# First attention of an audio tower: logarithm and exponential for square root, values by transfers, fills by GpSimd

## The chip, the cores and the metric

One core of one Trainium2 chip. The metric is the device time of one launch in microseconds (us). The engines are TensorE (PE; its weight loads are PEld), VectorE (DVE), ScalarE (ACT), GpSimd (POOL) and SyncE (SP), which here only issues transfers.

## The reference, cut to what matters

A tower of a tokenizer, two attentions and two feed-forward parts over 16 batch rows of 255 tokens with 64 features in float32. The change touches the first attention (8 heads of 8 features), whose scores are weakened by a distance:

```python
scores = einsum('bhqd,bhkd->bhqk', q, k) / sqrt(dk)
p_ = softmax(where(mask, scores, -1e+32)) * mask
distcum = cumsum(p_, axis=-1)
disttotal = p_.sum(-1, keepdims=True)
pos = abs(idx[:, None] - idx[None, :])
dist = sqrt(clip((disttotal - distcum) * pos, 0.0))
total_effect = clip(exp(dist * gamma), 1e-05, 100000.0)     # gamma = -softplus(gammas)
scores = where(mask, scores * total_effect, -1e+32)
p = softmax(scores)
out = einsum('bhqk,bhkd->bhqd', p, v)
```

## The kernel before, in words

The program is a row of blocks; at the end of each all engines meet. A prologue loads the weights (SP, semaphore `loaded`), fills buffers and prepares biases. A front block makes tokens, the convolution, and q, k and v of all 16 batch rows. The first attention follows (lines 605 to 861), then the other parts, which the change doesn't touch.

In the attention each of the 128 partitions holds one of 8 heads by one of 16 queries. A batch row has 16 groups of queries (j), and group j needs 16(j+1) keys; all groups stand packed in 2176 columns (`PACKED`). `S` holds scores, `Ex` the first exponentials and, shifted by one column as `Y`, the distances and effects; `Z` the weakened scores, `S2` the second exponentials, laid wide, `PT` their transposes, `Vm` the values with columns of ones, 128 columns for each head and half of the keys. Two buffers (u = 0, 1) of most tiles alternate.

Each engine runs its own hand-written order of steps through `pipeline`: a few steps written out, a hardware loop, and a few more written out. A turn, below, is one such step and handles one batch row. The engines meet by semaphores (`Signal`) alone, and each does its work strictly in the order of its `step` function. For batch row b:

- TensorE: `scores(b+1)` of PSUM banks 0 and 1 (L655), `weighted_values(b-2)` (L681), `scores(b+1)` of banks 2 to 4, `transposes(b-1)` of two thirds (L666), `projection(b-2)`, the last third of `transposes(b-1)`. The last third goes to the PSUM banks that the first third used, and waits until ScalarE has copied that one.
- ScalarE: `roots(b)` (L729, 16 instructions with Sqrt and a scale of each partition), `exponentials(b+1)` (L719, 16, bank by bank as VectorE's maxima come), `shifted_exponentials(b-1)` (L741, 16), `effects(b)` (L735, two halves of Y), `values(b-1)` (L751, two copies of V into Vm), `probabilities(b-1)` (L760, three copies from PSUM to PT). Tables are loaded where the function changes sets: ahead of the roots and ahead of the exponentials.
- VectorE: `scaled_scores(b-1)` (L827, and 16 minima L832), `masked_scores(b+1)` (L803, bank by bank, 16), `heads_outputs(b-2)` (L840, L842), `later_sums(b+1)` (the scan L812, small ones, the product with the distance L819), `added(b-2)`.
- SP: eight transfers of queries into the block-diagonal `Qd` for each row (L640), once the scores of two rows before are made.

The prologue's fills: VectorE `causal` (256 columns), `Qd` (4096), `Vm` (4352) and four of ones, before it waits for the weights; GpSimd `S2` (3072). SP loads the `tables` (distance, reset) in the front block; VectorE waits for them at L789.

Of the kernel before, what the change touches and what calls it, by code (L numbers as in the profile page):

```python
# [6 lines left out]
P = 128  # L7
B = 16
# [5 lines left out]
D = 64  # L14
H = 8
DK = D // H
# [10 lines left out]
STEPS_TO_ABS = 19  # L27
# [79 lines left out]
def build(nc, x_chunks, weights, packed_tables, out):  # L107
    cols, _ = weight_columns()
    top = ExitStack()
    with top:  # L110
# [129 lines left out]
        w_vector, w_scalar, w_tensor = sem("w_vector"), sem("w_scalar"), sem("w_tensor")  # L240
        with nc.Block() as block:
# [4 lines left out]
            @block.gpsimd  # L246
            def _(pool):
                nc.gpsimd.memset(S2[:], 0.0)

            @block.vector  # L250
            def _(dve):
# [5 lines left out]
                v.memset(causal[:], 0.0)  # L257
                v.memset(Qd[:], 0.0)
                st.link(v.memset(Vm[:], 0.0))
                for u in range(2):  # L260
                    for kb in range(2):
                        at = kb * H * P
                        ones = Vm[:, u, at + D:at + D + H * (P + DK)].rearrange("p (h s) -> p h s", h=H)[:, :, 0:DK]
                        last = v.memset(ones, 1.0)
                st.step(last)
# [93 lines left out]
        with ExitStack() as ctx:  # L359
# [68 lines left out]
            with nc.Block() as block:  # L428
# [105 lines left out]
                def _(pool):  # L534
# [13 lines left out]
                    pipeline(pool, step, AHEAD, BEHIND)  # L548

# [55 lines left out]
        with ExitStack() as ctx:  # L605
# [11 lines left out]
            q_landed = [sem(f"q_landed{u}") for u in range(2)]  # L617
            NB = len(BANKS)
# [3 lines left out]
            v_ready, y_ready1 = Signal("vm_ready"), Signal("dist_ready")  # L622
            s_ready, top_ready = Signal("s_ready", NB), Signal("top_ready", NB)
            e_ready, root_ready, te_ready, y_used = Signal("e_ready"), Signal("root_ready"), Signal("te_ready", 2), Signal("effects_used")
# [5 lines left out]
            with nc.Block() as block:  # L630
                @block.sync
                def _(sp):
                    open_signals(sp, [v_ready, y_ready1, s_ready, top_ready, e_ready, root_ready,
                              te_ready, y_used, s2_ready, t_ready, p_ready, pv_ready, o_ready, y_done, h_added])
                    with sp.Fori(0, B // 2) as i:
                        for u in range(2):
                            b = 2 * i + u
                            sp.wait_ge(s_ready.sem, s_ready.done(b, before=2))
                            for h in range(H):
                                sp.dma_start(Qd[D + h * DK:D + (h + 1) * DK, u, :, h, :],  # L640
                                             QT[h * DK:(h + 1) * DK, bass.ds(b * ROWS, ROWS)]
                                             .rearrange("p (j q) -> p j q", j=NQ)).then_inc(q_landed[u], 16)

                @block.tensor
                def _(pe):
# [25 lines left out]
                    def weighted_values(b, u):  # L671
                        pe.wait_ge(v_ready.sem, v_ready.done(b))
# [37 lines left out]
                def _(act):  # L710
# [13 lines left out]
                    def roots(b, u):  # L724
                        act.wait_ge(y_ready1.sem, y_ready1.done(b))
                        for j in SB_ORDER:
                            k = SLOT[j]
                            at = Y[:, u, OFF[j]:OFF[j] + SPAN[j]]
                            last = a.activation(at, at, ACT.Sqrt, scale=scale[:, u, k:k + 1])  # L729
                        last.then_inc(root_ready.sem, 1)  # L730

                    def effects(b, u):
                        act.wait_ge(root_ready.sem, root_ready.done(b))
# [11 lines left out]

                    def values(b, u):
                        act.wait_ge(pv_ready.sem, pv_ready.done(b, before=2))
                        for kb in range(2):
                            at = kb * H * P
                            mine = Vm[:, u, at:at + H * (P + DK)].rearrange("p (h s) -> p h s", h=H)[:, :, 0:DK]  # L750
                            last = a.activation(mine, V[:, bass.ds(b * TT + kb, 1), :]  # L751
                                                .rearrange("p t (h d) -> p (t h) d", h=H), ACT.Copy)
                        last.then_inc(v_ready.sem, 1)
# [10 lines left out]
                    def step(b, u, there):  # L764
# [8 lines left out]
                        if there(-1):  # L773
                            values(b - 1, 1 - u)
# [1039 lines left out]
```

## Time and profile before

| | |
|---|---|
| runs without a profile | 1121.99, 1123.43, 1124.95 us; median 1123.43 |
| the profiled execution | 1130.79 us; span 1129.0 us |
| busy PE, PEld | 855.0 us (76%), 695.2 us (62%) |
| busy DVE, ACT, POOL | 837.1 us (74%), 611.9 us (54%), 110.1 us (10%) |
| first attention | from about 140 to 560 us |
| busy at 300 to 400 us | ACT 92.9, DVE 81.8, PE 77.1 us; granted TensorE clock 0.70 |
| table loads in the attention | 16 ahead of L719, 16 ahead of L729, 1283 ns each |

Times in rows are us from the start of the span. A timeline's row is: start, duration, engine, line, operation, tiles, count; in brackets how long the engine had stood idle and what ended that. Neighbouring instructions of a kind are merged into one row. TensorE's granted clock is 1 at 2.4 GHz and 0.5 at 1.2 GHz. A row of one stretch gives for PE, PEld, DVE, ACT and POOL the busy us and the instructions, then the granted clock, the share of the transfer engines and GB/s.

### The profile page before, as it was taken

What the parts mean: (1) busy time and instruction counts of PE and PEld (TensorE: products, weight loads), DVE (VectorE), ACT (ScalarE), POOL (GpSimd) and SP (SyncE); (2) the same over time, 40 slices, a digit from 0 to 9 for tenths busy, and PEclk for the clock granted to TensorE, in tenths of its full rate; (3) what the DMA queues carried; (4) which work ended last, traced back from release to release, by engine and by line L of the source; (5) the groups of instructions that cost most, each with busy time, mean ns of one, the idle gap of its engine ahead of it and who ended that gap; (6) DMA issues with size and microseconds to landing.
All of it is one profiled execution on the core that took longest, in us unless ns stands there. A gap on an engine that the chain in (4) does not pass through costs nothing. (4 is left out here: it accounts for less than half of the span.)

```text
span 1129.0 us, 19353 instructions
## 1 busy us (share of the span) xinstructions
PE 855.0 (76%) x5743; PEld 695.2 (62%) x5743; DVE 837.1 (74%) x2769; ACT 611.9 (54%) x1388; POOL 110.1 (10%) x85
## 2 busy tenths in 40 slices
PE   5779834677876778876646899898676868589897
PEld 2668634567776677765534777777454646367665
DVE  5777746788878888776456888888378888477773
ACT  1232337999999999999302433433143333256652
POOL 1111000000000000000001121121043434000000
PEclk8886975766777667776857999999688989588987
DMA  1004000000000000000000000000000000000000
GB/s 47 20 19 160 2 8 2 5 4 2 2 2 3 4 2 2 2 1 0 1 1 1 1 0 0 0 0 1 1 2 0 0 0 1 1 1 0 0 1 38
DMA packets 20331, 9.52 MB, mean 8 GB/s; under 512 B 17728, under 2 KB 19776, under 8 KB 19904
## 3 DMA queue, kind: packets, MB, share of 16 engines
q1 hardware_dynamic: 20288, 8.99, 3.0%
q8 instruction: 21, 0.34, 0.1%
q14 instruction: 22, 0.18, 0.0%
HBM read 6.89 MB, written 1.05 MB: 7 GB/s over the span
## 5 line engine op out<-in xcount | busy, mean ns | idle before, releaser
L666 PE MATMUL psum<-W,S 128*128 128x128 f32 x384 | 90.4, 414 | 80.7 <-ACT S L741 72.2
L655 PE MATMUL psum<-QK,Qd 128*128 (+12 forms) x512 | 109.0, 374 | 36.7 <-DVE top L803 27.0
L655 PEld LDWEIGHTS psum<-QK,Qd 128*128 128x128 f32 x512 | 101.9, 248 | 46.6 <-DVE top L803 29.1
L666 PEld LDWEIGHTS psum<-W,S 128*128 128x128 f32 x384 | 72.5, 216 | 91.4 <-issue 54.7
L803 DVE CUSTOM_DVE_ANT_0 S<-psum,causal 128x256 f32<-128x256 f32 (+15 forms) x256 | 61.4, 296 | 74.5 <-PE psum L655 67.2
L218 PE MATMUL psum<-fill_x,fill_w 128*128 128x512 bf16 x225 | 88.0, 468 | 17.7 <-PEq L177 8.9
L681 PE MATMUL psum<-PT,Vm 128*128 128x128 f32 (+1 forms) x512 | 91.9, 340 | 3.5 <-issue 3.5
L1119 POOL TENSOR_TENSOR Wn<-Wn,winv 128x1024 f32<-128x1024 f32 x16 | 32.0, 2001 | 629.6 <-DVE winv L1157 629.6
L681 PEld LDWEIGHTS psum<-PT,Vm 128*128 128x128 f32 x512 | 79.8, 200 | 11.1 <-issue 4.4
L729 ACT ACTIVATE Ex<-Ex,scale 128x256 f32<-128x256 f32 (+15 forms) x256 | 78.3, 395 | 10.9 <-DVE Ex L819 10.7
L719 ACT ACTIVATE Ex<-S,top 128x256 f32<-128x256 f32 (+15 forms) x256 | 79.5, 395 | 3.6 <-DVE top L803 3.4
L812 DVE TENSOR_TENSOR_SCAN Ex<-tables_sb,Ex 128x2176 f32<-128x2176 f32 x16 | 74.8, 4675 | 7.8 <-ACT Ex L719 7.8
L741 ACT ACTIVATE S<-Z,top 128x16 f32<-128x16 f32 (+15 forms) x256 | 78.0, 394 | 2.4 <-DVE top L832 2.4
L1292 PE MATMUL psum<-Kd,Qw 128*128 128x512 f32 x64 | 42.2, 794 | 22.4 <-DVE Qw L1417 16.3
L760 ACT ACTIVATE PT<-psum 128x1024 f32<-128x1024 f32 x48 | 47.0, 1012 | 19.4 <-PE psum L666 19.4
L832 DVE TENSOR_REDUCE top<-Z 128x1 f32<-128x256 f32 (+15 forms) x256 | 52.9, 285 | 0.0
L218 PEld LDWEIGHTS psum<-fill_x,fill_w 128*128 128x128 bf16 x225 | 28.7, 130 | 37.7 <-issue 26.3
L1556 PE MATMUL psum<-moe_xT,W 128*128 128x256 f32 x128 | 43.0, 497 | 0.0
L1380 ACT ACTIVATE Aw<-Aw 128x1024 f32<-128x1024 f32 x16 | 16.9, 1056 | 48.2 <-POOL Aw L1396 48.2
L840 DVE RECIPROCAL inv<-psum 64x256 f32<-64x256 f32 x16 | 28.1, 1759 | 18.2 <-PE psum L681 17.8
L1391 POOL TENSOR_TENSOR Kd<-Kw,W 128x1024 f32<-128x1024 f32 x16 | 30.5, 1907 | 96.0 <-ACT Kw L1362 96.0
L827 DVE SCALAR_TENSOR_TENSOR Z<-Ex,S 128x1088 f32<-128x1088 f32 x32 | 39.8, 1285 | 0.0
(301 smaller groups left out, 1917.9 us busy)
## 6 DMA issues: line engine op xcount, KB each, us to landing
tables_sb<-tables SPq DMA_DIRECT2D x1, 2176.0 KB, 8.3
chunks<-x_chunks SPq DMA_DIRECT2D x16, 128.5 KB, 2.1
Qd<-QK SPq DMA_DIRECT2D x128, 8.0 KB
W<-weights SPq DMA_DIRECT2D x1, 1842.0 KB, 12.4
out<-h_all SPq DMA_DIRECT2D x1, 1024.0 KB, 3.9
W<-weights SPq DMA_DIRECT2D x1, 655.5 KB, 4.0
```

The lines of the kernel that those rows point to most:

```text
L218: nc.tensor.matmul(psum[:, bank, :], fill_w[:], fill_x[:], start=True, stop=True)
L655: last = t_.matmul(psum[:, (u * NB + n) % 2, at:at + SPAN[j]], Qd[:, u, j].rearrange("p h q -> p (h q)"), QK[:, bass.ds(b * ROWS, SPAN[j]) ...
L666: last = t_.transpose(psum[:, 2 + 2 * ((3 * u + c) % 2) + n // 4, (n % 4) * P:(n % 4 + 1) * P], S2[:, at:at + P], ident)
L681: last = t_.matmul(psum[:, 6 + u, kb * P:ROWS], vm[kb], mine, start=(h == 0 and kb == 0), stop=(h == H - 1 and kb == 0), skip_group_check= ...
L719: last = a.activation(Ex[:, u, OFF[j]:OFF[j] + SPAN[j]], S[:, u, OFF[j]:OFF[j] + SPAN[j]], ACT.Exp, bias=top1[:, u, k:k + 1], scale=-1.0)
L729: last = a.activation(at, at, ACT.Sqrt, scale=scale[:, u, k:k + 1])
L741: last = a.activation(S2[:, WIDE_OFF[j]:WIDE_OFF[j] + SPAN[j]], Z[:, OFF[j]:OFF[j] + SPAN[j]], ACT.Exp, bias=top2[:, u, j:j + 1], scale=-1.0)
L760: a.activation(PT[:, u, c * HALF * P:(c + 1) * HALF * P].rearrange("p (n q) -> p n q", q=P), psum[:, bank:bank + 2, :].rearrange("p k (n q ...
L803: last = v.tensor_tensor_reduce(S[:, u, OFF[j]:OFF[j] + SPAN[j]], psum[:, (u * NB + n) % 2, at:at + SPAN[j]], causal[:, 2 * P - SPAN[j]:], ...
L812: st.link(v.tensor_tensor_scan(Ex[:, u, 0:PACKED][:, ::-1], no_reset[:, ::-1], Ex[:, u, 0:PACKED][:, ::-1], 0.0, ALU.mult, ALU.add))
L832: last = v.tensor_reduce(top2[:, u, j:j + 1], Z[:, OFF[j]:OFF[j] + SPAN[j]], X, ALU.min)
L1556: last = t_.matmul(psum[:, HIDDEN_BANK + c // 2, (c % 2) * ROWS:(c % 2 + 1) * ROWS], w("w1", P)[:, c * P:(c + 1) * P], xT[:, u], start=Tru ...
```

## The change

The square root is made as exp(0.5 ln(.)): `roots` runs Ln with the same scale, and `effects` begins with one Exp over all 2176 columns of Y with a scale of 0.5, waits for it, and goes on as before. So that no logarithm meets zero, the distance table gets a floor of 1e-10 (by GpSimd, at the end of the front block) and the product with it a floor of 1e-20 of its first factor. ScalarE asks once for the table set that holds both functions. The values go into `Vm` by two transfers a row on SP, behind the queries of two rows later, in place of ScalarE's copies. The fills of `Vm`, `causal` and `Qd` move from VectorE to GpSimd.

```diff
--- before.py
+++ after.py
@@ -24,7 +24,7 @@
 TAPS = 5
 TAP_PAIRS = (TAPS + 1) // 2
 STEPS_TO_FILL = 2
-STEPS_TO_ABS = 19
+STEPS_TO_ABS = 17
 NEG = -1e30
 
 F32 = mybir.dt.float32
@@ -237,7 +237,7 @@
         Vm = sb(attn_ctx, "Vm", [P, 2, VM_COLS + P])
         S2 = sb(attn_ctx, "S2", [P, WIDE])
         tables_landed = sem("tables_landed")
-        w_vector, w_scalar, w_tensor = sem("w_vector"), sem("w_scalar"), sem("w_tensor")
+        w_vector, w_scalar, w_tensor, w_gpsimd = sem("w_vector"), sem("w_scalar"), sem("w_tensor"), sem("w_gpsimd")
         with nc.Block() as block:
             @block.sync
             def _(sp):
@@ -245,7 +245,17 @@
 
             @block.gpsimd
             def _(pool):
-                nc.gpsimd.memset(S2[:], 0.0)
+                g = nc.gpsimd
+                g.memset(Vm[:], 0.0).then_inc(w_gpsimd, 1)
+                g.memset(S2[:], 0.0)
+                g.memset(causal[:], 0.0)
+                g.memset(Qd[:], 0.0)
+                pool.wait_ge(w_gpsimd, 1)
+                for u in range(2):
+                    for kb in range(2):
+                        at = kb * H * P
+                        ones = Vm[:, u, at + D:at + D + H * (P + DK)].rearrange("p (h s) -> p h s", h=H)[:, :, 0:DK]
+                        g.memset(ones, 1.0)
 
             @block.vector
             def _(dve):
@@ -254,15 +264,6 @@
                 st.step(v.memset(fill_w[:], 0.0))
                 st.step(v.memset(fill_x[:], 0.0))
                 assert st.n == STEPS_TO_FILL
-                v.memset(causal[:], 0.0)
-                v.memset(Qd[:], 0.0)
-                st.link(v.memset(Vm[:], 0.0))
-                for u in range(2):
-                    for kb in range(2):
-                        at = kb * H * P
-                        ones = Vm[:, u, at + D:at + D + H * (P + DK)].rearrange("p (h s) -> p h s", h=H)[:, :, 0:DK]
-                        last = v.memset(ones, 1.0)
-                st.step(last)
                 dve.wait_ge(loaded, 16)
 
                 st.link(v.tensor_tensor(keep_high[:], w("sqrt_beta"), w("sqrt_beta"), ALU.mult))
@@ -546,6 +547,8 @@
                             g.tensor_tensor(rows, rows, bcast(w("tok_beta")[:, None, :], [P, TT, D]),
                                             ALU.add).then_inc(at["scaled"].sem, 1)
                     pipeline(pool, step, AHEAD, BEHIND)
+                    pool.wait_ge(tables_landed, 16)
+                    g.tensor_scalar(tables[:, 0], tables[:, 0], 1e-10, None, ALU.max)
 
                 @block.vector
                 def _(dve):
@@ -615,13 +618,14 @@
             out_wb = sb(ctx, "out_wb", [P, D])
             distance, no_reset = tables[:, 0], tables[:, 1]
             q_landed = [sem(f"q_landed{u}") for u in range(2)]
+            v_landed = [sem(f"v_landed{u}") for u in range(2)]
             NB = len(BANKS)
             PARTS = [slice(0, PACKED // 2), slice(PACKED // 2, PACKED)]
             SLOT = {j: NQ - 1 - j if j >= HALF else HALF + j for j in range(NQ)}
             prepared = sem("prepared")
...
@@ -630,16 +634,31 @@
             with nc.Block() as block:
                 @block.sync
                 def _(sp):
-                    open_signals(sp, [v_ready, y_ready1, s_ready, top_ready, e_ready, root_ready,
+                    open_signals(sp, [y_ready1, s_ready, top_ready, e_ready, log_ready, root_ready,
                               te_ready, y_used, s2_ready, t_ready, p_ready, pv_ready, o_ready, y_done, h_added])
-                    with sp.Fori(0, B // 2) as i:
+                    def queries(b, u):
+                        sp.wait_ge(s_ready.sem, s_ready.done(b, before=2))
+                        for h in range(H):
+                            sp.dma_start(Qd[D + h * DK:D + (h + 1) * DK, u, :, h, :],
+                                         QT[h * DK:(h + 1) * DK, bass.ds(b * ROWS, ROWS)]
+                                         .rearrange("p (j q) -> p j q", j=NQ)).then_inc(q_landed[u], 16)
+
+                    def values(b, u):
+                        sp.wait_ge(pv_ready.sem, pv_ready.done(b, before=2))
+                        for kb in range(2):
+                            at = kb * H * P
+                            mine = Vm[:, u, at:at + H * (P + DK)].rearrange("p (h s) -> p h s", h=H)[:, :, 0:DK]
+                            sp.dma_start(mine, V[:, bass.ds(b * TT + kb, 1), :]
+                                         .rearrange("p t (h d) -> p (t h) d", h=H)).then_inc(v_landed[u], 16)
+
+                    for u in range(2):
+                        queries(u, u)
+                    with sp.Fori(1, B // 2) as i:
                         for u in range(2):
-                            b = 2 * i + u
-                            sp.wait_ge(s_ready.sem, s_ready.done(b, before=2))
-                            for h in range(H):
-                                sp.dma_start(Qd[D + h * DK:D + (h + 1) * DK, u, :, h, :],
-                                             QT[h * DK:(h + 1) * DK, bass.ds(b * ROWS, ROWS)]
-                                             .rearrange("p (j q) -> p j q", j=NQ)).then_inc(q_landed[u], 16)
+                            queries(2 * i + u, u)
+                            values(2 * i + u - 2, u)
+                    for u in range(2):
+                        values(B - 2 + u, u)
 
                 @block.tensor
                 def _(pe):
@@ -669,7 +688,7 @@
                             last.then_inc(t_ready.sem, 1)
 
                     def weighted_values(b, u):
-                        pe.wait_ge(v_ready.sem, v_ready.done(b))
+                        pe.wait_ge(v_landed[u], 16 * (b - u) + 32)
                         pe.wait_ge(p_ready.sem, p_ready.done(b))
                         pe.wait_ge(h_added.sem, h_added.done(b, before=2))
                         probs = PT[:, u].rearrange("p (n q) -> p n q", q=P)
@@ -726,10 +745,12 @@
                         for j in SB_ORDER:
                             k = SLOT[j]
                             at = Y[:, u, OFF[j]:OFF[j] + SPAN[j]]
-                            last = a.activation(at, at, ACT.Sqrt, scale=scale[:, u, k:k + 1])
-                        last.then_inc(root_ready.sem, 1)
+                            last = a.activation(at, at, ACT.Ln, scale=scale[:, u, k:k + 1])
+                        last.then_inc(log_ready.sem, 1)
 
                     def effects(b, u):
+                        act.wait_ge(log_ready.sem, log_ready.done(b))
+                        a.activation(Y[:, u], Y[:, u], ACT.Exp, scale=0.5).then_inc(root_ready.sem, 1)
                         act.wait_ge(root_ready.sem, root_ready.done(b))
                         for part in PARTS:
                             a.activation(Y[:, u, part], Y[:, u, part], ACT.Exp, scale=-1.0).then_inc(te_ready.sem, 1)
@@ -743,15 +764,6 @@
                             if j in (HALF - 1, NQ - 1):
                                 last.then_inc(s2_ready.sem, 1)
 
-                    def values(b, u):
-                        act.wait_ge(pv_ready.sem, pv_ready.done(b, before=2))
-                        for kb in range(2):
-                            at = kb * H * P
-                            mine = Vm[:, u, at:at + H * (P + DK)].rearrange("p (h s) -> p h s", h=H)[:, :, 0:DK]
-                            last = a.activation(mine, V[:, bass.ds(b * TT + kb, 1), :]
-                                                .rearrange("p t (h d) -> p (t h) d", h=H), ACT.Copy)
-                        last.then_inc(v_ready.sem, 1)
-
                     def probabilities(b, u):
                         act.wait_ge(pv_ready.sem, pv_ready.done(b, before=2))
                         for c in range(3):
@@ -771,9 +783,9 @@
                         if there(0):
                             effects(b, u)
                         if there(-1):
-                            values(b - 1, 1 - u)
                             probabilities(b - 1, 1 - u)
                     act.wait_ge(prepared, 3)
+                    a.preload_act_table_set("natural_log_exp_and_others")
                     pipeline(act, step, AHEAD, BEHIND)
 
                 @block.vector
@@ -786,7 +798,6 @@
                     v.memset(oT[D:D + 1], 1.0)
                     v.tensor_copy(out_wb[0:D], w("out_w"))
                     v.tensor_copy(out_wb[D:D + 1], w("out_b")[D:D + 1]).then_inc(prepared, 1)
-                    dve.wait_ge(tables_landed, 16)
                     dve.wait_ge(prepared, 2)
                     v.tensor_scalar(causal[:, 2 * P - QB:], w("last_key"), -1.0, None, ALU.mult).then_inc(prepared, 1)
                     dve.wait_ge(prepared, 3)
@@ -816,7 +827,7 @@
                         v.reciprocal(scale[:, u, 0:HALF], Ex[:, u, 0:OFF[HALF] + 1:PAIR])
                         st.link(v.reciprocal(scale[:, u, HALF:], Ex[:, u, OFF[0]:OFF[HALF - 1] + 1:OFF[0]]))
                         v.tensor_scalar(scale[:, u], scale[:, u], gamma_sq[:], None, ALU.mult)
-                        v.tensor_tensor(Y[:, u], Y[:, u], distance, ALU.mult).then_inc(y_ready1.sem, 1)
+                        v.scalar_tensor_tensor(Y[:, u], Y[:, u], 1e-20, distance, ALU.max, ALU.mult).then_inc(y_ready1.sem, 1)
                         st.end()
 
                     def scaled_scores(b, u):
```

## Rows read from the trace of the kernel before

**Rows 1.** Waits of 200 to 500 us: us in total, times, longest us.

```profile
DVE S L803 <- PE psum L655: 46.4, 12, 4.2
```

**Rows 2.** ScalarE's timeline, one turn of the loop: start us, us.

```profile
348.47 1.92 ACT L760 ACTIVATE PT<-psum 128x1024 f32<-128x1024 f32 x2
...
358.78 1.28 ACT L719 ACT_TABLE_LOAD   x1
...
360.08 2.08 ACT L719 ACTIVATE Ex<-S,top 128x256 f32<-128x256 f32 x6
...
362.44 2.93 ACT L719 ACTIVATE Ex<-S,top 128x192 f32<-128x192 f32 x10 [0.29 <-DVE top L803]
...
365.27 4.88 ACT L741 ACTIVATE S<-Z,top 128x16 f32<-128x16 f32 x16
...
370.05 2.10 ACT L735 ACTIVATE Ex<-Ex 128x1088 f32<-128x1088 f32 x2
...
372.05 0.39 ACT L751 ACTIVATE Vm<-V 128x64 f32 x2
...
372.34 1.91 ACT L760 ACTIVATE PT<-psum 128x1024 f32<-128x1024 f32 x2
```

**Rows 3.** TensorE's timeline, the same turn.

```profile
349.53 1.97 PE L666 MATMUL psum<-W,S 128*128 128x128 f32 x8 [0.48 <-ACT PT L760]
...
355.04 5.45 PE L681 MATMUL psum<-PT,Vm 128*128 128x256 f32 x32
...
360.33 1.94 PE L655 MATMUL psum<-QK,Qd 128*128 x14
```

**Rows 4.** VectorE's timeline, the same turn.

```profile
361.55 0.36 DVE L803 CUSTOM_DVE_ANT_0 S<-psum,causal 128x192 f32<-128x192 f32 x1 [3.89 <-PE psum L655]
```

**Rows 5.** ScalarE's timeline, last copy of PT for rows 0, 1 and 13.

```profile
209.59 1.02 ACT L760 ACTIVATE PT<-psum 128x1024 f32<-128x1024 f32 x1 [1.21 <-PE psum L666]
...
233.05 1.02 ACT L760 ACTIVATE PT<-psum 128x1024 f32<-128x1024 f32 x1 [1.15 <-PE psum L666]
...
518.81 1.02 ACT L760 ACTIVATE PT<-psum 128x1024 f32<-128x1024 f32 x1 [1.22 <-PE psum L666]
```

**Rows 6.** TensorE's timeline, the first turn of the loop.

```profile
207.61 1.94 PE L666 MATMUL psum<-W,S 128*128 128x128 f32 x8 [1.46 <-ACT PT L760]
...
217.68 1.94 PE L655 MATMUL psum<-QK,Qd 128*128 x14
```

**Rows 7.** One microsecond of the same late turn, all engines' busy time.

```profile
354.00:355.00 1.00, 1.00 (x5) 0.94 (x5) 1.00 (x6) 1.00 (x4) 0.00 (x0) 0.55 0.00 0
```

**Rows 8.** Source line 640 in SP's queue: ns min/median/max, first and last start.

```profile
L640 SPq DMA_DIRECT2D Qd<-QK x128: 695/707/914, 141.4 to 464.9; - x128
```

**Rows 9.** Instruction groups of VectorE: busy us, mean ns, idle before.

```profile
L827 DVE SCALAR_TENSOR_TENSOR Z<-Ex,S 128x1088 f32<-128x1088 f32 x32 | 39.8, 1285 | 0.0
...
L819 DVE TENSOR_TENSOR Ex<-Ex,tables_sb 128x2176 f32<-128x2176 f32 x16 | 38.7, 2420 | 0.0
```

**Rows 10.** TensorE's timeline, draining of the stage.

```profile
519.93 8.23 PE L681 MATMUL psum<-PT,Vm 128*128 128x256 f32 x32 [1.16 <-issue]
```

**Rows 11.** ScalarE's timeline, filling of the stage.

```profile
192.45 1.28 ACT L719 ACT_TABLE_LOAD   x1 [1.81 <-DVE top L803]
```

**Rows 12.** All engines' timeline, the prologue.

```profile
0.74 2.66 POOL L248 MEMSET S<- 128x3072 f32 x1 [0.29 <-POOLq L1807]
...
4.80 0.26 PE L303 MATMUL psum<-W 64*64 64x1 f32 x1 [4.80 <-DMA W<-weights]
...
10.63 0.16 DVE L268 TENSOR_TENSOR keep_high<-W 128x64 f32<-128x64 f32 x1
...
15.39 0.16 DVE L291 TENSOR_TENSOR gamma_sq<-soft 128x1 f32<-128x1 f32 x1
```

**Rows 13.** Timelines of GpSimd and VectorE, end of the front stage.

```profile
123.34 0.45 POOL L546 TENSOR_TENSOR h_all<-h_all,W 128x128 f32<-128x128 f32 x1 [0.19 <-POOL h_all L542]
...
140.41 0.48 DVE L782 MEMSET oT<- 128x512 f32 x1 [0.80 <-PEq L428]
```

More of the change, by code:

```diff
@@ L621, in build @@
             prepared = sem("prepared")
-            v_ready, y_ready1 = Signal("vm_ready"), Signal("dist_ready")
+            y_ready1 = Signal("dist_ready")
             s_ready, top_ready = Signal("s_ready", NB), Signal("top_ready", NB)
-            e_ready, root_ready, te_ready, y_used = Signal("e_ready"), Signal("root_ready"), Signal("te_ready", 2), Signal("effects_used")
+            e_ready, log_ready, root_ready, te_ready, y_used = Signal("e_ready"), Signal("log_ready"), Signal("root_ready"), Signal("te_ready", 2), Signal("effects_used")
             s2_ready, t_ready, p_ready = Signal("s2_ready", 2), Signal("t_ready", 3), Signal("p_ready", 3)
```

## The prediction

> **What bounds the kernel now.** I read the page first: its slices show ScalarE full from about 200 to 500 us, which is the first attention. The share alone would say that ScalarE is the bound there. So I asked for the waits of that stretch: VectorE stands for 46.4 us in 12 turns for TensorE's scores [rows 1], which a bound ScalarE doesn't explain. Then I read the timelines of ScalarE, TensorE and VectorE over one turn, to see who waits for whom at the last.
>
> One turn handles one batch row on each engine, and its marks repeat every 23.87 us: the first copy of the probabilities starts at 348.47 and again at 372.34 [rows 2]. The reader is to follow one closed chain through the turn. ScalarE starts the first copy of PT at 348.47. TensorE waits 0.48 us for it [rows 3] and starts the last third of the transposes at 349.53. It then works without a stop, in program order: transposes, the scores of banks 0 and 1 of the next row, the weighted values (355.04), and at 360.33 the scores of banks 2 and on [rows 3]. VectorE has waited 3.89 us for these and starts on bank 2 at 361.55 [rows 4]. ScalarE has waited 0.29 us for VectorE and takes up the remaining ten exponentials at 362.44; shifted exponentials from 365.27, effects from 370.05, values from 372.05, first copy at 372.34 [rows 2]. The sum is 1.06 + 10.80 + 1.22 + 0.89 + 2.83 + 4.78 + 2.00 + 0.29 = 23.87 us, the turn exactly. This chain bounds the loop. It does not pass through the roots, nor through either table load: both loads (the one at 358.78 is shown, the other, ahead of the roots, is alike) lie in the stretch in which TensorE does its 10.80 us, and ScalarE still reaches the exponentials 0.29 us too early.
>
> It was not so from the start. The last copy of PT comes at 209.59, 233.05 and, 13 turns after the first, 518.81 [rows 5]. The first turn is 23.46 us, and in it TensorE needed 10.07 us from transposes to bank 2 (207.61 to 217.68) [rows 6]. The late turns need 10.80, since TensorE's clock rises from its 1.2 to its 2.4 GHz level later in them, 5 us into the run: the us from 354 has a granted share of 0.55 [rows 7]. So 23.46 is ScalarE's own bound and 23.87 the chain's: two bounds lie 0.4 us apart, and what is taken from one alone is worth nearly nothing.
>
> **The change part by part, in the loop.** Table loads: each is 1.28 us [rows 2] and the next activation comes 0.02 us behind it, while two activations otherwise overlap by 0.10 (4.88 from 365.27 ends at 370.15, the next starts at 370.05) [rows 2]. So a load costs ScalarE 1.4 us, two of them 2.8 us a turn. In the chain they are worth nothing; what covers them is TensorE's 10.80 us.
> The Trainium skill (ScalarE: Activation LUTs, What ACT_TABLE_LOAD costs) puts a switch at about 1283 ns of load and a further 1380 ns of drain, 2.66 us. The load agrees with the row, the drain doesn't stand in it; by that page two switches would give ScalarE 5.3 us in place of 2.8.
>
> The new exponential over all of Y: its two halves of 1088 take 2.10 us, the second starting 0.10 us before the first ends, so one is 1.10 and a column some 0.83 ns; an instruction of 2176 columns takes 2.00 us; it starts 0.10 early as its neighbours do. The next one waits for it, so it loses its overlap and takes a handover: 0.02 us, as behind a load [rows 2], is the lower end, ten times that the upper; I take 0.05. Together 2.05 us, and it stands in effects, between the shifted exponentials and the first copy, thus **in the chain**. Logarithm for square root: same columns, same scale operand, taken as equal; the roots aren't in the chain. Values leave ScalarE: 0.29 us, in the chain (372.05 to 372.34). They become two transfers on SP, behind the eight of the queries. An issue of those takes 707 ns [rows 8], 5.7 us a turn. A values transfer has up to eight times as many pieces; its issue costs between 0.7 and 5.7 us, and with the upper end SP is busy 17 of 25 us. The values of a row are asked for two turns ahead of their use, and the queries likewise over a turn. I take zero.
>
> VectorE's product with the floor is the form of L827: 1285 ns for 1088 columns, at most 2.57 us for 2176 against 2.42 now (L819) [rows 9]. VectorE has 3.9 us of idle time a turn; zero.
>
> The new turn is 23.87 - 0.29 + 2.05 = 25.63 us. TensorE's idle time before the last transposes grows from 0.48 to 2.2 us, and nothing else in its order moves. How the clock then rises is the open term: if it comes as early as in [rows 6], the turn is 0.73 shorter, 24.9; and I let it come a little earlier still, 24.6. The other end is the 8.23 us of the weighted values of row 13 [rows 10], against 5.45 in the loop [rows 3], 2.8 us more. But there no scores came ahead of them; in the loop some 5.5 us of other work do, so I keep a quarter, 0.7, and 26.3. I take 25.63, as 10.80 is what the loop had settled at and lies between the ends.
>
> Thirteen turns: 333.2 us. Before they took 518.81 - 209.59 = 309.2. **Loop: +24.0 us.**
>
> **Ahead of the loop and behind it.** Filling: three loads stand ahead of exponentials before the first last third. The load at 192.45 comes when ScalarE has already waited 1.81 us for VectorE's maxima [rows 11], and its exponentials then meet VectorE's later banks, so the loads that stand behind such a wait are mostly covered; the one between the roots of row 0 and the exponentials of row 1 is open. I take that one, 1.4, and 0.25 from the first; against it the new 1.76. Net +0.1 (between -2.4, all three open, and +1.8, none). Draining: two loads go, 2.8, and 1.76 comes: -1.0.
>
> Prologue: VectorE starts its weight work at 10.63 and ends at 15.55, which is 4.92 us, and ahead of it stand fills that go to GpSimd [rows 12]. TensorE uses the weights at 4.80, so it could end at 9.7. But GpSimd now fills 4352 + 3072 + 256 + 4096 columns. Its fill of 3072 takes 2.66 us, 0.87 ns a column, so these are 10.2 us, and the four fills of ones some 0.6. It ends at about 11.6, and the stage with it: -3.9 us. Ends: -5.8 (GpSimd costs nothing) and +8 (each column at twice the price beside VectorE's reads); I take the row, as VectorE filled beside it.
>
> The distance floor on GpSimd follows its last front work at 123.8 [rows 13]. At 0.87 ns a column, or at twice that, it takes 1.9 to 3.8 us; VectorE begins the next stage at 140.41, so 12 us of the last rows' front work cover it. Zero.
>
> **Sum** against the profiled execution (1130.79 us, span 1129.0): 24.0 + 0.1 - 1.0 - 3.9 = +19.2, so 1150.0. The runs shown have a median of 1123.43, 7.4 below that execution. I carry the difference over unscaled: **1142.6 us**.
>
> **The rivals.** (a) *ScalarE alone is the bound*, the other side. For it: its share, and the first turns of 23.46. Then a turn is 23.46 - 2.8 - 0.3 + 2.05 = 22.4, thirteen are 291.2, -18.0, and with the ends -22.8: 1100.6 us. Against it: the chain above. It decides only if TensorE's run from last transposes to bank 2 is under 10.8 - 3.2 = 7.6 us; the shortest one that I found is 10.07. Chance 0.07.
> (b) *The loads drain the engine as well, and VectorE becomes the bound*. VectorE's own work is 23.87 - 3.89 = 20.0 us a turn; thirteen are 260, 49 less, with the ends 1069 us. Against it: the rows show no idle time beside a load, and the same chain stands in the way. Chance 0.02. By the page of the Trainium skill named above this would be the outcome if ScalarE were the bound; the trace speaks against it.
> (c) *The loads stay*, if the set that is asked for doesn't serve both functions at every place. ScalarE's own turn is then 23.46 - 0.3 + 2.05 = 25.2, still under 25.6. The loop is as forecast, and filling and draining lose 1.65 and 2.8: 1147 us. Chance 0.04.
> (d) *SP becomes the bound*: it needs over 10 us for each issue of values. Each us of a turn over 25.6 costs 13. Chance 0.02.
>
> **How the numbers follow.** The forecast has 0.85. Its ends: turns of 24.6 give -13.4, 1129, and a prologue of -5.8 gives 1127; turns of 26.3 give +8.7, 1151, and a slower fill 1153. Range 1127 to 1153; what is left out is (a), (b), (d) and the far ends, under 2 in 10. About 0.3% (3.4 us) is what a measurement of this kernel can tell from no change. Faster: (a), (b): 0.09. Same: the far low end, 0.03. Slower: 0.88.
>
> **What would show it.** In the changed profile: turns of about 25.6 us between last copies of PT; no table load between the first exponentials and the end of the stage; a new activation of 128x2176 at 2.0 us; ScalarE waiting about 3 us a turn, in place of 0.29, for VectorE's maxima within the exponentials; TensorE waiting 2.2 us for the first copy; VectorE still waiting for bank 2; GpSimd last in the prologue. Turns of 22.4 with ScalarE over 95% busy would prove me wrong, and so would a TensorE that keeps its high clock through the transposes.

## The result, and the profile after

The changed kernel takes 1143.04 us (median of 4 runs, 1142.26 to 1144.20) against 1122.84 for the kernel before (4 runs): ratio 1.0178, 95% interval 1.0160 to 1.0196, so it is slower by 20.2 us. Its profiled execution takes 1142.26 us with a span of 1140.4. That is 11.4 us more than the span of before; the profiled execution of before had itself been 8 us above its median, and the first experiment asks where.

ScalarE's timeline over one turn of the loop, which answers to [rows 2]:

```profile
383.56 1.92 ACT L772 ACTIVATE PT<-psum 128x1024 f32<-128x1024 f32 x2
386.62 1.02 ACT L772 ACTIVATE PT<-psum 128x1024 f32<-128x1024 f32 x1 [1.15 <-PE psum L685]
387.54 4.88 ACT L748 ACTIVATE Ex<-Ex,scale 128x256 f32<-128x256 f32 x16
392.32 2.06 ACT L738 ACTIVATE Ex<-S,top 128x256 f32<-128x256 f32 x6
396.29 2.92 ACT L738 ACTIVATE Ex<-S,top 128x192 f32<-128x192 f32 x10 [1.91 <-DVE top L814]
399.12 4.88 ACT L762 ACTIVATE S<-Z,top 128x16 f32<-128x16 f32 x16
403.90 2.00 ACT L753 ACTIVATE Ex<-Ex 128x2176 f32<-128x2176 f32 x1
405.94 2.11 ACT L756 ACTIVATE Ex<-Ex 128x1088 f32<-128x1088 f32 x2
407.95 1.92 ACT L772 ACTIVATE PT<-psum 128x1024 f32<-128x1024 f32 x2
```

The load between roots and first exponentials is gone: the latter follow at 392.32. So are the values. What has come is the 2.00 us at 403.90, and in the middle of the exponentials a wait of 1.91 us where [rows 2] have 0.29. The time of the loads was not won; it turned into this wait. Over 200 to 530 us, in total, times, and the longest:

```profile
ACT Ex L738 <- DVE top L814: 33.0, 13, 3.3
PE psum L685 <- ACT PT L772: 30.2, 13, 3.2
```

TensorE in the same turn and at the start of the chain in the next, as in [rows 3]:

```profile
384.62 1.97 PE L685 MATMUL psum<-W,S 128*128 128x128 f32 x8 [2.24 <-ACT PT L772]
386.38 2.68 PE L674 MATMUL psum<-QK,Qd 128*128 x12
388.89 5.45 PE L700 MATMUL psum<-PT,Vm 128*128 128x256 f32 x32
394.18 1.94 PE L674 MATMUL psum<-QK,Qd 128*128 x14
...
409.01 1.97 PE L685 MATMUL psum<-W,S 128*128 128x128 f32 x8 [2.25 <-ACT PT L772]
...
414.64 5.52 PE L700 MATMUL psum<-PT,Vm 128*128 128x256 f32 x32
419.99 1.94 PE L674 MATMUL psum<-QK,Qd 128*128 x14
```

It now waits 2.24 us for the first copy, 0.48 before. From transposes to bank 2 it needs 9.56 us here (384.62 to 394.18) and 10.98 in the next turn (409.01 to 419.99); a third kind of turn, the one from 359.74, needs 10.04. Before, all late turns needed 10.80.

What differs between these runs is when TensorE's granted clock rises. Each run begins at a granted clock of 0.50, the 1.2 GHz level, and ends at 1.00, the 2.4 GHz level; the microsecond with a share in between dates the rise:

```profile
363.00:364.00 1.00, 1.00 (x6) 0.94 (x6) 1.00 (x6) 1.00 (x5) 0.00 (x0) 0.71 0.00 0
...
387.00:388.00 1.00, 1.00 (x7) 0.89 (x6) 1.00 (x6) 1.00 (x3) 0.00 (x0) 0.77 0.00 0
...
414.00:415.00 1.00, 1.00 (x6) 0.96 (x5) 0.63 (x6) 1.00 (x5) 0.00 (x0) 0.61 0.00 0
```

By my estimate from the shares 0.71, 0.77 and 0.61 it comes 3.8, 2.8 and 5.8 us into the runs of 10.04, 9.56 and 10.98 us. In the run before, of 10.80 us, [rows 7] put it at 5.4. Each microsecond more at the low level makes the run about half a microsecond longer.

The last copies of PT for row 0 and row 13, as in [rows 5]:

```profile
211.44 1.02 ACT L772 ACTIVATE PT<-psum 128x1024 f32<-128x1024 f32 x1 [1.21 <-PE psum L685]
...
536.87 1.02 ACT L772 ACTIVATE PT<-psum 128x1024 f32<-128x1024 f32 x1 [1.21 <-PE psum L685]
```

Thirteen turns take 325.4 us, 25.03 each, and come in threes of 24.4, 25.8 and 24.9.

The prologue, all engines, as in [rows 12]:

```profile
0.72 3.72 POOL L249 MEMSET Vm<- 128x4352 f32 x1 [0.29 <-POOLq L1818]
...
4.39 2.66 POOL L250 MEMSET S<- 128x3072 f32 x1
4.91 0.23 DVE L269 TENSOR_TENSOR keep_high<-W 128x64 f32<-128x64 f32 x1 [3.71 <-DMA W<-weights]
...
5.17 1.92 DVE L270 TENSOR_SCALAR keep_low<-keep_high 128x64 f32<-128x64 f32 x1
...
7.29 3.55 POOL L252 MEMSET Qd<- 128x4096 f32 x1
...
7.70 0.34 DVE L274 TENSOR_TENSOR conv_x<-W,keep_low 128x192 f32<-128x192 f32 x1
...
8.22 2.74 DVE L279 TENSOR_SCALAR qkv_x<-W 128x64 f32<-128x64 f32 x3
...
14.34 1.28 ACT L404 ACT_TABLE_LOAD   x1 [0.88 <-PEq L241]
```

VectorE starts at 4.91, soon after the weights, as forecast, but a scalar product of 64 columns takes 1.92 us (it ends at 7.09, just behind GpSimd's fill of S2 at 7.05) and three more take 2.74 us, until GpSimd's fill of Qd has ended at 10.84. The front block begins at 14.34, 1.7 us earlier than at 16.05 before, not 3.9.

GpSimd and VectorE at the end of the front, and VectorE's first work in the attention, as in [rows 13]:

```profile
120.17 5.70 POOL L551 TENSOR_SCALAR tables_sb<-tables_sb 128x2176 f32<-128x2176 f32 x1
...
120.14 0.17 DVE L409 RECIPROCAL conv_ln_rstd<-conv_ln_std 128x2 f32<-128x2 f32 x1 [0.34 <-ACT conv_ln_std L404]
120.34 5.31 DVE L411 TENSOR_TENSOR conv_ln_rstd<-conv_ln_rstd,W 128x2 f32<-128x2 f32 x1
...
142.99 0.48 DVE L794 MEMSET oT<- 128x512 f32 x1 [0.80 <-PEq L429]
```

GpSimd's floor takes 5.70 us, and a VectorE product of two columns, 0.16 us elsewhere, takes 5.31 us beside it. The attention starts at 142.99 against 140.41, although the front had started 1.7 us earlier: the front has lost 4.3 us.

### The profile page after: what moved, and what is told of

Same layout as the page of the kernel before. It is cut to its first block and busy times, and to the rows that moved or that the text cites. A ratio compares the mean times of both kernels' runs of the same rounds, so it can differ in the third digit from the quotient of the medians.

```text
span 1140.4 us, 19336 instructions
## 1 busy us (share of the span) xinstructions
PE 829.5 (73%) x5743; PEld 676.9 (59%) x5743; DVE 839.1 (74%) x2762; ACT 595.3 (52%) x1340; POOL 123.6 (11%) x93
## 3 DMA queue, kind: packets, MB, share of 16 engines
q1 hardware_dynamic: 53568, 10.04, 4.4%
## 5 line engine op out<-in xcount | busy, mean ns | idle before, releaser
L674 PE MATMUL psum<-QK,Qd 128*128 (+12 forms) x512 | 99.3, 351 | 37.0 <-DVE top L814 28.3
L674 PEld LDWEIGHTS psum<-QK,Qd 128*128 128x128 f32 x512 | 93.4, 229 | 45.5 <-DVE top L814 29.6
L218 PE MATMUL psum<-fill_x,fill_w 128*128 128x512 bf16 x225 | 85.6, 456 | 16.4 <-PEq L177 8.9
L748 ACT ACTIVATE Ex<-Ex,scale 128x256 f32<-128x256 f32 (+15 forms) x256 | 78.1, 397 | 11.3 <-DVE Ex L830 11.3
```

What stands on the lines that cost most here:

```text
L218: nc.tensor.matmul(psum[:, bank, :], fill_w[:], fill_x[:], start=True, stop=True)
L674: last = t_.matmul(psum[:, (u * NB + n) % 2, at:at + SPAN[j]], Qd[:, u, j].rearrange("p h q -> p (h q)"), QK[:, bass.ds(b * ROWS, SPAN[j]) ...
L748: last = a.activation(at, at, ACT.Ln, scale=scale[:, u, k:k + 1])
```

## The experiments

**Where the profiled execution of before had lost 8 us** (`before_again`). The kernel before, without an edit.

> The kernel before, unchanged. The question is where its first profiled execution, 7 to 8 us above the median of its runs, had lost them. Theory: in the later stages, where TensorE's clock rises and falls at other moments from one execution to the next; then the end of the first attention comes again at 559 to 561 us, the turns settle again at 23.9 us, and what follows takes 562 to 570. Rival: in the first attention, whose turns would then be 23.3 to 23.5 us and its end at 553 us.

Measured: 1124.57 us (10 runs), ratio 0.9997 [0.9983, 1.0010] to the other runs of before. Its profile, whole and at the last addition of the attention:

```profile
560.93 0.29 DVE L847 TENSOR_TENSOR h_all<-h_all,psum 128x128 f32<-128x128 f32 x1 [0.75 <-PE psum L689]
...
core 0: 1124.6 us, clock 0.809
```

The attention ends at 561 us, as 560 in the first trace, and the late turns are 23.89 us again; here they are so from the first one, so the thirteen take 310.6 us against 309.2. What follows takes 563.4 us here and 569.2 in the first trace. So stages that no edit touches differ by 6 us between two executions of one kernel. The theory held in where the time was lost. Its cause, TensorE's clock, is only made likely: in what follows the attention TensorE is busy 448.7 us in the first trace and 443.0 here, at granted clocks of 0.85 and 0.86, while VectorE (425.8 and 425.9) and ScalarE (213.1 both) are busy alike. The two totals may be compared by medians and the two traces only up to the attention's end.

**The chain, or ScalarE's queue** (`no_second_exp`).

```diff
-                        last.then_inc(log_ready.sem, 1)
+                        last.then_inc(root_ready.sem, 1)
...
-                        act.wait_ge(log_ready.sem, log_ready.done(b))
-                        a.activation(Y[:, u], Y[:, u], ACT.Exp, scale=0.5).then_inc(root_ready.sem, 1)
...
-                            a.activation(Y[:, u, part], Y[:, u, part], ACT.Exp, scale=-1.0).then_inc(te_ready.sem, 1)
+                            a.activation(Y[:, u, part], Y[:, u, part], ACT.Exp, scale=0.5).then_inc(te_ready.sem, 1)
```

> The changed kernel without the exponential over 2176 columns: the effects are made of half the logarithm, so they are the roots themselves and the last exponential is left out of the computation. Two table loads a turn are gone against the kernel before and nothing has come in. Theory (a chain through TensorE bounds the loop): a turn is 23.87 - 0.29 = 23.6 us at the late clock and 22.9 at the early one, so the kernel takes 1115 to 1124 us. Rival (ScalarE's queue bounds the loop): 23.46 - 2.8 - 0.3 = 20.4 us a turn, 1085 us.

The kernel leaves an exponential out, so its output is not the reference's; it serves the timing alone. Measured: 1103.97 us, ratio 0.9798 [0.9780, 0.9816]. The turns are 22.26 us on average. Neither number was met: the time lies below my 1115 to 1124 and well above the rival's 1085. ScalarE's timeline says which of the two bounds:

```profile
391.25 4.88 ACT L748 ACTIVATE Ex<-Ex,scale 128x256 f32<-128x256 f32 x16
396.03 2.08 ACT L738 ACTIVATE Ex<-S,top 128x256 f32<-128x256 f32 x6
400.40 2.92 ACT L738 ACTIVATE Ex<-S,top 128x192 f32<-128x192 f32 x10 [2.30 <-DVE top L812]
```

With nothing to do but wait, ScalarE stands 2.30 us for VectorE's maxima, as it never would if its own queue bounded. The chain holds, but its TensorE part ran shorter than I had allowed: 9.49 us on average (8.85 and 9.96 in alternate late turns), not 10.07 to 10.80. The rest of the turn fits: 22.26 - 9.49 = 12.77, against 13.07 - 0.29 = 12.78 from the chain before.

**The same work in another place** (`exp_with_logs`). The exponential moves from the start of `effects` to the end of `roots`.

```diff
                         last.then_inc(log_ready.sem, 1)
+                        act.wait_ge(log_ready.sem, log_ready.done(b))
+                        a.activation(Y[:, u], Y[:, u], ACT.Exp, scale=0.5).then_inc(root_ready.sem, 1)

                     def effects(b, u):
-                        act.wait_ge(log_ready.sem, log_ready.done(b))
-                        a.activation(Y[:, u], Y[:, u], ACT.Exp, scale=0.5).then_inc(root_ready.sem, 1)
```

> The changed kernel with the exponential over 2176 columns right behind the logarithms, ahead of the first exponentials of the next row, in place of behind the shifted ones. The same work, in the stretch of ScalarE's order that lies beside TensorE's run. Theory: the 2.05 us leave the chain, so a turn falls from 25.03 to ScalarE's own 22.4 to 22.6 us, ScalarE waits under 0.5 us a turn for VectorE's maxima, and the kernel takes 1107 to 1112 us. Rival (ScalarE's work counts wherever it stands): no change, 1143 us.

Measured: 1106.72 us, ratio 0.9842 [0.9819, 0.9864], 0.3 us under the lower end of the expectation. This is the plainest evidence for the chain: not one instruction more or less, 36 us less. The mean turn is 22.23 us, as short as the 22.26 of `no_second_exp`, which doesn't do this work at all. ScalarE's timeline:

```profile
396.70 2.02 ACT L751 ACTIVATE Ex<-Ex 128x2176 f32<-128x2176 f32 x1
398.63 4.89 ACT L738 ACTIVATE Ex<-S,top 128x256 f32<-128x256 f32 x16
403.42 4.88 ACT L762 ACTIVATE S<-Z,top 128x16 f32<-128x16 f32 x16
408.21 2.10 ACT L756 ACTIVATE Ex<-Ex 128x1088 f32<-128x1088 f32 x2
410.21 1.91 ACT L772 ACTIVATE PT<-psum 128x1024 f32<-128x1024 f32 x2
412.87 1.02 ACT L772 ACTIVATE PT<-psum 128x1024 f32<-128x1024 f32 x1 [0.76 <-PE psum L685]
```

The 2.02 us stand at 396.70, in the stretch that TensorE's run covers, and the exponentials go through in one piece. The turn is 22.4 and 22.0 us alternately, which is the bound by ScalarE's order that rival (a) had worked out. That bound isn't free of TensorE: it contains a wait of 1.15 or 0.76 us for the last third of the transposes. The turn fell by 2.80 us, more than the 2.05 that were moved, because TensorE's run was shorter too, 9.6 and 8.7 us in alternate late turns.

**Further in the same direction** (`effects_first`). The effects too go ahead of the first exponentials.

```diff
                             roots(b, u)
+                            effects(b, u)
                         if there(1):
                             exponentials(b + 1, 1 - u)
                         if there(-1):
                             shifted_exponentials(b - 1, 1 - u)
-                        if there(0):
-                            effects(b, u)
```

> As exp_with_logs, and the effects too move ahead of the first exponentials. Theory: the chain through TensorE becomes another 2.1 us shorter than ScalarE's own 22.4 us a turn and stops to bound; ScalarE's queue is then the bound, it never waits for VectorE's maxima, and the turn stays at 22.4 us: 1106 to 1111 us, no gain beyond exp_with_logs. If the chain still bounded, a turn would be 20.5 us and the kernel 1085 us.

Measured: 1133.09 us, ratio 1.0070 [1.0047, 1.0093]: 26 us worse than `exp_with_logs`. The theory fell at a cover that I hadn't named. ScalarE:

```profile
401.30 1.00 ACT L772 ACTIVATE PT<-psum 128x1024 f32<-128x1024 f32 x1
403.45 1.02 ACT L772 ACTIVATE PT<-psum 128x1024 f32<-128x1024 f32 x1 [1.15 <-PE psum L685]
405.75 1.02 ACT L772 ACTIVATE PT<-psum 128x1024 f32<-128x1024 f32 x1 [1.28 <-PE psum L685]
406.67 4.88 ACT L748 ACTIVATE Ex<-Ex,scale 128x256 f32<-128x256 f32 x16
```

The effects had stood between the shifted exponentials and the copies, and in that time TensorE made the second third of the transposes. With nothing there, the copies wait 1.15 us for the second and 1.28 us for the last third; a turn is 23.91 us (the roots begin at 382.76 and at 406.67). The prediction for `exp_with_logs` was safe only since it left the effects in place. The same order with the floor on VectorE (`effects_first_floor`):

> As effects_first, with the floor on VectorE in the attention's first microseconds. The two parts lie in different stages, so they add: 5.2 us less than effects_first, 1101 to 1106 us, below the kernel before by some 20 us. Rival (the front's gain is lost again at the filling of the attention): as effects_first.

Measured: 1124.64 us, ratio 1.0003 [0.9989, 1.0017]. The level missed the expected 1101 to 1106 just as `effects_first` had missed its own, and the step between the two was 8.5 us rather than 5.2; the attention starts at 137.9 us in place of 144.5, a difference of 6.6 us, and 1.9 lie outside the front, unexplained. In all traces with GpSimd's floor in one piece the attention starts at 143.0 to 145.9 us, in the three with the floor on VectorE at 137.2 to 137.9, so in one execution or another the floor costs 5 to 9 us.

**The floor** (`floor_on_vector`).

```diff
-                    pool.wait_ge(tables_landed, 16)
-                    g.tensor_scalar(tables[:, 0], tables[:, 0], 1e-10, None, ALU.max)
...
                     dve.wait_ge(prepared, 3)
+                    dve.wait_ge(tables_landed, 16)
+                    v.tensor_scalar(tables[:, 0], tables[:, 0], 1e-10, None, ALU.max).then_inc(floored, 1)
+                    dve.wait_ge(floored, 1)
```

> The changed kernel with the floor of the distance table on VectorE, in the first microseconds of the attention, where it waits for TensorE. Theory: GpSimd's 5.7 us instruction holds back a two-input instruction of VectorE (5.3 us for 2 columns) and with it the whole front; without it the attention starts 4 to 5 us earlier and the kernel takes about 1138.5 us. Rival, as forecast: it is hidden, 1143 us. The floor should take VectorE 1.2 to 2.4 us and show nowhere.

Measured: 1137.89 us, ratio 1.0104 [1.0084, 1.0123], 5.2 us less than the changed kernel by the medians and 8 by the ratios to the kernel before, whose own median was 2.3 us higher in this round of runs. VectorE's timeline:

```profile
137.94 0.48 DVE L792 MEMSET oT<- 128x512 f32 x1 [0.80 <-PEq L429]
...
139.80 1.29 DVE L803 TENSOR_SCALAR tables_sb<-tables_sb 128x2176 f32<-128x2176 f32 x1
```

The attention starts 5.05 us earlier and the floor takes VectorE 1.29 us while it waits for TensorE. The zero of the forecast was a cost of 5 us or more.

**In pieces** (`floor_in_pieces`).

```diff
-                    g.tensor_scalar(tables[:, 0], tables[:, 0], 1e-10, None, ALU.max)
+                    for c in range(8):
+                        piece = tables[:, 0, c * PACKED // 8:(c + 1) * PACKED // 8]
+                        g.tensor_scalar(piece, piece, 1e-10, None, ALU.max)
```

> The changed kernel with the floor still on GpSimd, in eight instructions of 272 columns. Theory: GpSimd holds VectorE's two-input instruction for as long as its own instruction runs, 5.3 of 5.7 us; in pieces of 0.7 to 0.8 us it can hold it for one piece at a time, so no VectorE instruction of the front takes over 1.1 us and the kernel takes 1139 to 1141 us. Rival (what counts is the work, not the length of an instruction): the sum of the delays stays at 5 us, 1143 us.

GpSimd's eight pieces and the VectorE product that had taken 5.31 us:

```profile
120.92 6.84 POOL L553 TENSOR_SCALAR tables_sb<-tables_sb 128x272 f32<-128x272 f32 x8
...
121.09 0.25 DVE L411 TENSOR_TENSOR conv_ln_rstd<-conv_ln_rstd,W 128x2 f32<-128x2 f32 x1
...
126.82 0.99 DVE L413 TENSOR_SCALAR xn<-h_all,conv_ln_moments,conv_ln_rstd 128x64 f32<-128x64 f32 x2
```

The product takes 0.25 us, and the worst of the others are two at 126.82 that take 0.99 us together (0.54 elsewhere), so no hold is longer than one GpSimd instruction, here 0.86 us, as expected. The attention starts at 139.91, 3.1 us earlier, and ends 2.3 us earlier (its last addition starts at 575.17, in the changed kernel at 577.48). Yet the median is 1143.70, ratio 1.0180 [1.0133, 1.0228]: the forecast of 1139 to 1141 was missed, and the number is the rival's. The profiled executions differ where no edit reaches: what follows the attention takes 566.0 us here and 562.6 in the changed kernel, a difference that two executions of one kernel show as well. So the traces speak for the theory in the front, and the medians don't confirm that it gains time.

**The fills** (`fills_on_vector`). The three fills and the ones stand on VectorE again, as before.

```diff
-                g.memset(Vm[:], 0.0).then_inc(w_gpsimd, 1)
...
+                v.memset(causal[:], 0.0)
+                v.memset(Qd[:], 0.0)
+                st.link(v.memset(Vm[:], 0.0))
```

> The changed kernel with the fills of Vm, causal and Qd back on VectorE. Theory: moving them gave 1.7 us, so this takes 1.7 more, 1144.7 us; VectorE's scalar products of the weights take 0.2 us again in place of 1.9 and 2.4. Rival, as forecast: 3.9 us more, 1147. The difference is near what can be told, so the start of the front stage in the profile decides (16.0 against 14.3 us).

Measured: 1144.52 us (1143.13 to 1151.76), ratio 1.0175 [1.0150, 1.0199], 1.5 us more than the changed kernel by the medians and nothing by the ratios (1.0178), so the totals can't tell. The front's first ScalarE instruction:

```profile
16.03 1.28 ACT L403 ACT_TABLE_LOAD   x1 [0.88 <-PEq L241]
```

16.03 against 14.34: 1.7 us is what the move of the fills gives at the start of the front. VectorE's scalar products take 0.20 us again, and three 0.56, so GpSimd's fills were what held them.

**The values** (`values_on_scalar`). ScalarE's two copies stand ahead of the probabilities again, with their signal, and SP's `values` is gone.

```diff
                         if there(-1):
+                            values(b - 1, 1 - u)
                             probabilities(b - 1, 1 - u)
```

> The changed kernel with the values copied by ScalarE again, ahead of the probabilities, and no transfers for them. Theory: the copies lie in the chain with 0.29 us a turn, so the mean turn is 25.3 us in place of 25.03 and the kernel takes 1146 to 1148 us, unless TensorE's clock takes up a part of it. Rival (hidden): 1143.

Measured: 1152.10 us, ratio 1.0275 [1.0232, 1.0317], 9 us more, about twice the 3 to 5 us expected. A turn is 25.55 us, 0.52 more: 0.29 are the copies, and the rest is TensorE's run, whose mean grows from 10.19 to 10.42 us. Its timeline, with a run of 11.03 us:

```profile
390.71 1.97 PE L673 MATMUL psum<-W,S 128*128 128x128 f32 x8 [2.53 <-ACT PT L769]
...
401.74 1.95 PE L662 MATMUL psum<-QK,Qd 128*128 x14
```

In this execution the attention started at 145.9 us, 2.9 later than in the profile of the changed kernel. Kernels whose front is the same in code as the changed one's show it at 143.0 to 145.9, so that part isn't the values' doing.

**Both repairs** (`exp_with_logs_floor`): the edits of `exp_with_logs` and `floor_on_vector` together.

> Both repairs: the exponential behind the logarithms, and the floor on VectorE in the attention's first microseconds. Theory: 36 us from the one and 5 from the other, in different stages, so 1100 to 1103 us, the fastest kernel of the study, below the kernel before by 22 us (ratio 0.980). Rival (the gain of the front is lost at the filling): 1106.7.

Measured: 1101.29 us (1100.91 to 1102.12), ratio 0.9821 [0.9782, 0.9861]. It beats both kernels: 21 us under the kernel before and 42 under the changed one. It is 5.4 us under `exp_with_logs`; by the profiles the attention starts 7.3 us earlier, at 137.24, and ends 7.5 earlier, so the floor's gain reaches the end of the attention whole.

## Why the prediction was right, and where its steps were not

The total was forecast at 1142.6 and came at 1143.0. It was not right in every step. By the two traces:

| step | forecast, us | measured, us |
|---|---|---|
| prologue (front begins at 16.05, now 14.34) | -3.9 | -1.7 |
| distance floor in the front | 0 | +4.3 |
| filling (first last copy, from the attention's start) | +0.1 | -0.7 |
| thirteen turns (309.2, now 325.4) | +24.0 | +16.2 |
| draining (last copy of row 13 to last addition) | -1.0 | -0.1 |
| up to the end of the attention | +19.2 | +17.9 |
| later stages | 0 | -6.5 |

**The chain** was the right mechanism, and rival (a) fell. Its fixed parts fit to 0.01 us: 23.87 - 10.80 = 13.07 before; 25.03 - 10.19 = 14.84 after; the forecast's 2.05 - 0.29 = 1.76 gives 14.83. For `values_on_scalar`, 25.55 - 10.42 = 15.13 against 15.12. Where the exponential lies in the chain it costs its full price, and where it lies beside it (`exp_with_logs`) the turn is as short as without it (`no_second_exp`). One reading of mine was loose: I called the 23.46 us of the first turn ScalarE's own bound, but they contain 1.15 us of waiting for TensorE [rows 5].

**The mis-sized term** is TensorE's run in the chain. I had taken 10.80 us because the loop had settled there; it is 10.19 on average after the change, in a cycle of 10.04, 9.56 and 10.98. Thirteen times 0.61 is 7.9 us, the whole difference of the loop. I had named the clock as the open term, and it is what moved: it rises 3.8, 2.8 and 5.8 us into the run, on average earlier than the 5.4 before, and at 5.8 the run is even longer than before. What decides when it rises stays open. The lower end, 24.6 us a turn, held the mean but not each turn (24.4), and I had given no reason for going below 24.9: the early run of 10.07 was not the shortest possible, as `no_second_exp` (8.85) shows. The loads' 2.8 us were indeed worth nothing here, and rival (a)'s test value of 7.6 us was never met.

**The step that failed** is the zero for the distance floor. I had asked whether GpSimd had time, and not what its instruction does to VectorE. At 2.62 ns a column it was also slower than my 0.87 to 1.74. The prologue's term failed in the same way, by what GpSimd's instructions do to VectorE's: GpSimd ended its fills at 11.3 us, near the forecast 11.6, but VectorE ended at 13.85, held up twice, and set the end. The Trainium skill (GPSIMD Engine Reference, Specifications) says that GpSimd shares its interfaces to SBUF, the on-chip memory that holds the tiles, with VectorE and contends with instructions that have two SBUF inputs or run in a two-port mode. For the floor, which reads and writes, the trace agrees: the product of two inputs, 0.16 us, took 5.31. Beside the fill of Qd, which only writes, products of two inputs ran in their usual time.

**The sum** came within half a microsecond of the median by luck: the loop was 7.8 us too dear, the prologue and floor together 6.5 too cheap, and the ends within 1. The traces' difference is 17.9 up to the end of the attention, the medians' 20.2; the 2.3 between them I can't place, since executions differ by as much: by 3 us in the front and by 6 in the later stages.

Rival (b) fell with (a): two loads a turn less won nothing there, and VectorE waits for TensorE as before. Rival (c) fell: no load stands in the loop. Rival (d) fell: an issue of values takes 0.67 us, at the cheap end of the bound, and SP waits for TensorE, 230.5 us in all.

## What to carry to other kernels

A busy share of 93% (92.9 of 100 us, ScalarE's in the kernel before) doesn't make an engine the bound. Close the chain of one turn from the timelines, with every handover, until its parts add up to the turn; then price each instruction by whether it stands in that chain. Here work in it cost its full price and work beside it nothing. Moving 2 us across that border was worth 36 us over 16 rows: thirteen times 2.05 is 27, and the rest came with TensorE's shorter runs. Before moving on in that direction, ask which wait the moved work had covered.

Work that is moved to GpSimd needs two checks: whether GpSimd has the time, and which VectorE instructions run beside it, since one of these can be held for the whole length of GpSimd's instruction.

## What the runs showed of the hardware

- GpSimd's fills held VectorE's scalar products with one input (0.2 us became 1.92, and three of them 2.74) until a fill ended (once S2's, once Qd's), while VectorE's two-input products beside the fill of Qd ran at their usual 0.2 to 0.34 us. GpSimd's floor, which also reads, held a two-input product (5.31 us). In eight pieces it held it 0.09 us.
- The loop's turns fall into a rhythm: 23.89 us before, threes of 24.4, 25.8 and 24.9 after, alternating 22.4 and 22.0 in `exp_with_logs`. TensorE's run in the chain goes with it, 10.80, then 10.04, 9.56, 10.98, and so does the moment at which its granted clock goes from 0.50 to 1.00, by estimate 5.4 us into the run, then 3.8, 2.8 and 5.8. The two copies of `values_on_scalar`, 0.29 us a turn, made the turn 0.52 us longer (25.55 against 25.03), as TensorE's mean run grew by 0.23 us with them.
- A transfer of 32 KB in pieces of 32 bytes takes SP no longer to issue (0.67 us) than one of 8 KB in pieces of 64 (0.71). It lands 2.3 us after its issue.
